# The last stage of a four-layer model: products on a spare bank, one bias product per tile, turns two tiles ahead, smaller routing groups, weights split during routing

### Which function is being tuned?

```python
def _L1_ffn_ref(x, router_w, router_b, expert_w, expert_b):   # x is layer-normed
    logits = jnp.einsum('bsd,ed->bse', x, router_w) + router_b
    probs = jax.nn.softmax(logits, axis=-1)
    weights = jnp.max(probs, axis=-1)
    top1 = jnp.argmax(probs, axis=-1)
    y_all = jnp.einsum('bsd,eod->bseo', x, expert_w) + expert_b
    y = jnp.take_along_axis(y_all, top1[:, :, None, None], axis=2)[:, :, 0, :]
    return y * weights[:, :, None]
...
x = x + _L1_ffn_ref(_layernorm(x, axis=-1), ...)
```

### What does the change do?

Six things change, all in the last stage. (1) When the table is there and the scatter of sequence 59 has landed, PE makes 28 bf16 products of 512 columns into a bank that nothing reads, ahead of the first tile. (2) The bias is held as its high part and its rest on two partitions, and one product takes the place of two. (3) Three buffers stand in place of two for the normalized tile, its transposes and the result, and transposes run two tiles ahead; the ring of tiles has 10 places in place of 6. (4) Routing groups have 4 pairs (8 sequences) in place of 8 pairs. (5) The weights are split between the pairs of the routing, not in `prepare`. (6) The choice, the weights and the addresses of a group come at the next 0th, 1st and 2nd pair, and `places` at the 1st.

```diff
-    GROUP = 8
+    GROUP = 4
...
-    NB = 6
+    NB, NT = 10, 3
+    WARM = 28
...
-        bias_hi, bias_lo = sb("bias_hi", [1, E, C], F32R), sb("bias_lo", [1, E, C], F32R)
-        one = sb("one", [1, P], F32R)
+        bias = sb("bias", [2, E, C], F32R)
+        minus_one = sb("minus_one", [2, P], F32R)
...
-                sp.wait_ge(M.scattered, 16 * S.n_seq)
+                sp.wait_ge(M.scattered, 16 * (S.n_seq - 1))
+                sp.wait_ge(M.scattered_most, 16)
...
-                    if p >= GROUP and p % GROUP == 4:
+                    if p >= GROUP and p % GROUP == 1:
                         places(p // GROUP - 1)
...
-                    wait(pe, M.mlo_ready, t - 1)
+                    wait(pe, M.mlo_ready, t - NT + 1)
...
-                    wait(pe, M.y_ready, t - 1)
-                    pe.matmul(y_ps[t % 2], one[:], bias(bias_hi), start=True, stop=False)
-                    pe.matmul(y_ps[t % 2], one[:], bias(bias_lo), start=False, stop=False)
+                    wait(pe, M.y_ready, t - NT + 1)
+                    pe.matmul(y_ps[t % NT], minus_one[:], bias[:, bass.ds(e, 1), :].rearrange("p e c -> p (e c)"),
+                              start=True, stop=False)
...
                 pe.wait_ge(M.bias_split, 1)
+                pe.wait_ge(M.wlo_ready, E)
+                pe.wait_ge(M.scattered_most, 16)
+                for _ in range(WARM):
+                    pe.matmul(spare, ones16[:], chosen[:].rearrange("p g s e -> p (g s e)"), start=True, stop=True)
                 turn_m(0)
+                turn_m(1)
                 for t in range(TILES):
-                    if t + 1 < TILES:
-                        turn_m(t + 1)
+                    if t + 2 < TILES:
+                        turn_m(t + 2)
                     times_w(t)
...
+                def round_w(e):
+                    act.activation(W.hi[:, :, e, :], W.raw[:, e], ACT.Copy).then_inc(M.whi_ready, 1)
...
-                    if p % GROUP == 2 and p > GROUP:
+                    if p % GROUP == 0 and p:
                         act.wait_ge(M.logits_ready, p // GROUP)
                         act.activation(exp[:], logit[:], ACT.Exp).then_inc(M.exp_done, 1)
+                    if 10 <= p < 10 + 2 * E and p % 2 == 0:
+                        round_w((p - 10) // 2)
...
+                def rest_w(e):
+                    dve.wait_ge(M.whi_ready, e + 1)
+                    tt(W.lo[:, :, e, :], W.raw[:, e], W.hi[:, :, e, :].bitcast(F32), ALU.subtract).then_inc(M.wlo_ready, 1)
...
+                    if g >= 0 and p % GROUP == 0:
+                        choose(g)
                     if g >= 0 and p % GROUP == 1:
-                        choose(g)
-                    if g >= 0 and p % GROUP == 3:
                         weigh(g)
-                    if g >= 0 and p % GROUP == 5:
+                    if g >= 0 and p % GROUP == 2:
                         address(g)
+                    if 11 <= p < 11 + 2 * E and p % 2 == 1:
+                        rest_w((p - 11) // 2)
+                    if p == 9:
+                        split_bias()
...
-                prepare(nc, S, "W4", [(W.hi[:, :, e, :], W.lo[:, :, e, :], raw[:, e]) for e in range(E)], norms=1,
-                        starts=(lambda sp: sp.dma_start(S.bias_row[:], a["expert_b"]).then_inc(bias_loaded, 16),
-                                lambda sp: sp.wait_ge(bias_loaded, 16)))
-                routed_experts(nc, S, "M4", W, R, out)
+                prepare(nc, S, "ln4", norms=1)
+                routed_experts(nc, S, "M4", W, R, a["expert_b"], out)
```

More of the change, by code:

```diff
@@ L172, in layouts @@
     columns = {**a, "L1_ffn_router_w": a["L1_ffn_router_w"].T}
-    expert_b = np.concatenate([a["L1_ffn_expert_b"].reshape(1, E * C), np.ones((1, P), np.float32)], 1)
+    expert_b = a["L1_ffn_expert_b"].reshape(E * C)
     return {
@@ L1639, in mixture_mlp, with routed_experts @@
         clear(nc, own_sems)
-def routed_experts(nc, S, L, W, R, out_dram):
+def routed_experts(nc, S, L, W, R, bias_dram, out_dram):
     NP = S.n_seq // 2
-    GROUP = 8
+    GROUP = 4
     GS, NG = 2 * GROUP, NP // GROUP
@@ L1680, in routed_experts @@
         fill_row = sb("fill_row", [1, E])
-        bias_hi, bias_lo = sb("bias_hi", [1, E, C], F32R), sb("bias_lo", [1, E, C], F32R)
-        one = sb("one", [1, P], F32R)
+        room = S.raw[0:2, E * KT * C:].rearrange("p (n c) -> p n c", n=2)
+        bias_row, bias_hi = room[:, 0, :], room[:, 1, :].bitcast(F32R)
+        bias = sb("bias", [2, E, C], F32R)
+        minus_one = sb("minus_one", [2, P], F32R)
         tile = sb("tile", [P, NB, ROW])
-        m_normed = sb("m_normed", [P, 2, C])
-        mT = [sb("mT_hi", [P, 2, KT, P], F32R), sb("mT_lo", [P, 2, KT, P], F32R)]
+        m_normed = sb("m_normed", [P, NT, C])
+        mT = [sb("mT_hi", [P, NT, KT, P], F32R), sb("mT_lo", [P, NT, KT, P], F32R)]
         nT_ps = [S.bank[n].rearrange("p (k t) -> p k t", k=KT) for n in range(2)]
@@ L1692, in routed_experts @@
         count_ps = S.bank[6][:, 0:E]
-        mT_ps = [S.bank[n][:, 0:KT * P].rearrange("p (k t) -> p k t", k=KT) for n in range(2)]
-        y_ps = [S.bank[2 + n][:, 0:C] for n in range(2)]
-        names = ("set bias_rounded bias_split shifted meta n_ready tn_ready nhi_ready nlo_ready dots_made dots_read gate_step logits_ready exp_done "
+        mT_ps = [S.bank[n][:, 0:KT * P].rearrange("p (k t) -> p k t", k=KT) for n in (0, 1, 5)]
+        y_ps = [S.bank[2 + n][:, 0:C] for n in range(NT)]
+        spare = S.bank[7]
+        names = ("set bias_loaded bias_rounded bias_split whi_ready wlo_ready shifted meta n_ready tn_ready nhi_ready nlo_ready dots_made dots_read gate_step logits_ready exp_done "
                  "chosen_ready so_far_ready place_made place_step slots_ready weighed count_made table_step table_ready "
-                 "scattered filled m_ready mT_made mhi_ready mlo_ready y_made y_ready").split()
+                 "scattered scattered_most filled m_ready mT_made mhi_ready mlo_ready y_made y_ready").split()
         M = named(**{n: sem(n) for n in names})
@@ L1705, in _ @@
             def _(sp):
+                sp.dma_start(bias_row, bias_dram.partition_broadcast(2)).then_inc(M.bias_loaded, 16)
                 sp.wait_ge(M.set, 3)
@@ L1773, in turn_m @@
                     pe.wait_ge(M.m_ready, t + 1)
-                    wait(pe, M.mlo_ready, t - 1)
+                    wait(pe, M.mlo_ready, t - NT + 1)
                     for k in range(KT):
-                        last = pe.transpose(mT_ps[t % 2][:, k, :], m_normed[:, t % 2, k * P:(k + 1) * P], S.ident[:])
+                        last = pe.transpose(mT_ps[t % NT][:, k, :], m_normed[:, t % NT, k * P:(k + 1) * P], S.ident[:])
                     last.then_inc(M.mT_made, 1)
@@ L1781, in times_w @@
                     pick = lambda w, k: w[:, k, bass.ds(e, 1), :].rearrange("p e c -> p (e c)")
-                    bias = lambda w: w[:, bass.ds(e, 1), :].rearrange("p e c -> p (e c)")
-                    wait(pe, M.y_ready, t - 1)
-                    pe.matmul(y_ps[t % 2], one[:], bias(bias_hi), start=True, stop=False)
-                    pe.matmul(y_ps[t % 2], one[:], bias(bias_lo), start=False, stop=False)
+                    wait(pe, M.y_ready, t - NT + 1)
+                    pe.matmul(y_ps[t % NT], minus_one[:], bias[:, bass.ds(e, 1), :].rearrange("p e c -> p (e c)"),
+                              start=True, stop=False)
                     pe.wait_ge(M.mlo_ready, t + 1)
                     for k in range(KT):
-                        last = mm3(pe, y_ps[t % 2], [m[:, t % 2, k, :] for m in mT],
+                        last = mm3(pe, y_ps[t % NT], [m[:, t % NT, k, :] for m in mT],
                                    [pick(w, k) for w in (W.hi, W.lo)], False, k == KT - 1)
@@ L1828, in norm_m @@
                     act.wait_ge(loaded[b], 16 * (t // NB + 1))
-                    wait(act, M.mT_made, t - 1)
-                    act.activation(m_normed[:, t % 2, :], tile[:, b, 0:C], ACT.Identity, bias=tile[:, b, C:C + 1],
+                    wait(act, M.mT_made, t - NT + 1)
+                    act.activation(m_normed[:, t % NT, :], tile[:, b, 0:C], ACT.Identity, bias=tile[:, b, C:C + 1],
                                    scale=tile[:, b, C + 1:C + 2]).then_inc(M.m_ready, 1)
@@ L1834, in round_m @@
                     act.wait_ge(M.mT_made, t + 1)
-                    wait(act, M.y_made, t - 1)
-                    act.activation(mT[0][:, t % 2], mT_ps[t % 2], ACT.Copy).then_inc(M.mhi_ready, 1)
+                    wait(act, M.y_made, t - NT + 1)
+                    act.activation(mT[0][:, t % NT], mT_ps[t % NT], ACT.Copy).then_inc(M.mhi_ready, 1)
                 norm_m(0)
+                norm_m(1)
                 for t in range(TILES):
-                    if t + 1 < TILES:
-                        norm_m(t + 1)
+                    if t + 2 < TILES:
+                        norm_m(t + 2)
                     round_m(t)
@@ L1935, in _, with split_bias @@
```

(26 more changed lines are left out.)

### Where does the old version spend its time?

The page is one execution under the profiler, slowest core; times in us unless marked ns, Lnnn a source line. Parts: engine busy times, 40 slices in busy tenths (PEclk is TensorE's granted clock), DMA queues, the critical chain, the costliest instruction groups (busy, mean ns, idle before and its releaser), DMA issues. The chain is left out here.

```text
span 3477.7 us, 86101 instructions
## 1 busy us (share of the span) xinstructions
PE 3121.1 (90%) x27032; PEld 2675.1 (77%) x27032; DVE 2660.7 (77%) x6901; ACT 1785.5 (51%) x6607; POOL 1454.3 (42%) x1620
## 2 busy tenths in 40 slices
PE   3999999698898898889599999999899999978498
PEld 2777777487777777778599999999777777757376
DVE  5888888688888888888577777777688888863232
ACT  3777777544443343444344444444377777764132
POOL 1544544355555555555322222222144544433433
PEclk9999999799999999999799999999999999985555
DMA  5000000000000000000100000000100000001332
GB/s 189 17 15 12 15 15 9 24 32 8 9 9 8 9 9 9 8 9 10 33 13 9 12 12 9 12 9 7 40 17 12 15 15 15 9 13 50 100 98 74
DMA packets 55911, 85.93 MB, mean 25 GB/s; under 512 B 6783, under 2 KB 42624, under 8 KB 55041
## 3 DMA queue, kind: packets, MB, share of 16 engines
q1 hardware_dynamic: 47202, 65.65, 5.9%
q0 software_dynamic: 6528, 16.92, 1.3%
q10 hardware_dynamic: 2080, 2.10, 0.2%
HBM read 57.21 MB, written 28.48 MB: 25 GB/s over the span
## 5 line engine op out<-in xcount | busy, mean ns | idle before, releaser
L536 ACT ACTIVATE L_probs<-bank,L_neg_max 128x128 f32<-128x128 f32 x2048 | 720.2, 388 | 269.3 <-DVE L_neg_max L613 269.3
L536 ACT ACTIVATION_READ_ACCUMULATOR L_probs<-bank,L_neg_max 128x1 f32 x2048 | 467.9, 228 | 0.0
L67 PE MATMUL bank<-W_hi,M_nT_hi 128*128 128x384 f32 x1024 | 379.9, 371 | 76.6 <-DVE M_qkv L1203 70.9
L619 DVE COPY L_probsT<-bank 128x512 f32<-128x512 f32 x512 | 351.6, 687 | 125.3 <-PE bank L442 122.2
L1503 ACT ACTIVATE M_inter<-bank 128x512 f32<-128x512 f32 x256 | 152.9, 597 | 433.4 <-PE bank L69 433.4
L613 DVE TENSOR_REDUCE L_neg_max<-bank 128x4 f32<-128x512 f32 x512 | 327.7, 681 | 32.3 <-PE bank L433 32.3
L68 PE MATMUL bank<-W_hi,M_nT_lo 128*128 128x384 f32 x1024 | 346.9, 339 | 0.0
L69 PE MATMUL bank<-W_lo,M_nT_hi 128*128 128x384 f32 x1024 | 346.5, 338 | 0.0
L442 PE MATMUL bank<-constants,L_probs 128*128 128x128 f32 x2048 | 331.5, 284 | 14.7 <-ACT L_probs L536 6.4
L1551 DVE TENSOR_TENSOR M_inter_lo<-M_inter,M_inter_hi 128x512 fp32r<-128x512 f32 x256 | 185.0, 723 | 187.1 <-ACT M_inter_hi L1504 180.5
L1329 POOL TENSOR_TENSOR M_qkv_odd<-M_qkv_odd,M_qkv_part 128x384 f32<-128x384 f32 x192 | 193.7, 1009 | 291.7 <-ACT M_qkv_part L1089 291.7
(11 more groups left out here) (304 smaller groups left out, 9578.7 us busy)
## 6 DMA issues: line engine op xcount, KB each, us to landing
L_ctx_in<-in_ctx SPq DMA_DIRECT2D x64, 256.0 KB, 2.6
M_tile<-M_sorted SPq DMA_DIRECT2D x72, 130.0 KB
raw_weights<-in_weights SPq DMA_DIRECT2D x2, 4096.0 KB, 13.6
hs<-M_hs SPq DMA_DIRECT2D x64, 128.0 KB, 1.7
M_hs<-hs SPq DMA_DIRECT2D x32, 256.0 KB, 2.6
x_all<-in_x SPq DMA_DIRECT2D x6, 1024.0 KB, 7.7
M_sorted<-M_fill SPq DMA_DIRECT2D x16, 130.0 KB
x_all<-in_x ACTq DMA_DIRECT2D x2, 1024.0 KB, 15.2
```

The costliest lines, as they stand in the source:

```text
L67: pe.matmul(out, left[0], right[0], start=first, stop=False)
L536: last = act.activation(probs[:, k % 2, i, :], score_bank[u][:, i, :], ACT.Exp, bias=neg_max[:, u, i:i + 1], scale=-1.0, accum_out=sums[:, ...
L619: dve.tensor_copy(probsT[:, k % 2], pT_ps).then_inc(pT_ready, 1)
```

### How fast was the old version?

| what | value |
|---|---|
| time, median of 3 runs | 3457.23 us (3455.21 to 3459.33) |
| the profiled execution's own time | 3479.61 us |
| its span in the profile | 3477.7 us |
| busy share of the span: PE, DVE, ACT, POOL | 90%, 77%, 51%, 42% |
| granted TensorE clock, mean of the span | 0.93 |
| last product of the layer before, first product of the routing | in the windows 3100 to 3105 us and 3115 to 3120 us |
| PE busy from 3240 to 3260 us (no product) | 0.00 us |
| tile loop, first and last slices | from about 3269 us to about 3467 us |

### What was predicted before the run?

Where the change acts, PE was taken to bound the kernel at the low clock. 3457 less 88 us for the tile loop and 8 us net ahead of it gave 3361 us, with a range of 3325 to 3422 us.

### What happened to the run time?

Run time went down by 2.8%.

| | before | after |
|---|---|---|
| time, median of 4 runs | 3456.72 us | 3358.61 us |
| ratio to before, 95% interval | | 0.9717 (0.9701 to 0.9734) |
| tile loop in the trace, first transpose to the end of the last product | 3269.06 to 3466.52 us: 197.5 us | 3235.69 to 3349.08 us: 113.4 us |
| the profiled execution's own time, and its span | 3479.61 us, 3477.7 us | 3363.55 us, 3361.7 us |
| fillers behind the experts' rows, time of their issue | 24.50 us | 8.12 us |

The change took 98 us off by the medians. The two profiled executions lie 116 us apart, and 84 us of that are in the tile loop. The profiled execution of the kernel before took 22.9 us more than its median, and the excess lies ahead of the loop: its routing (first transpose to last router product) took 103.2 us and its fillers 24.50 us, where two kernels of the experiments with the same routing show 85.8 us and 8.81 us.

The account below looks back on a forecast made before the run.

Parts of the forecast that it names:

- 88 us forecast for the loop: Tile loop: 72 tiles at 1.5 us, 108 us in all instead of 196 us, so 88 us less.
- The spare products raise it for the loop: Last stage: the 28 spare products, its densest work, were expected to raise the clock shortly before the rows land.
- That the clock can rise under dense products: Near 650 us the clock fell to 0.80 in a thin window; five microseconds of dense products brought back 1.00.
- One product of ten is worth up to 20 us at the low clock, and nothing more at the high one: Tile loop: dropping one product saves up to 0.27 us per tile, 20 us; at the high clock inside the 1.5 us.
- The tile at the high clock, 1.5 us and 108 us in all: Tile loop at the risen clock: 1.5 us per tile in place of 2.72 us, 108 us in place of 196 us.
- The floor by POOL's indirect transfers, 1.26 us per tile: Tile loop: back-to-back transfers take 0.96 + 0.30 = 1.26 us, so 72 outputs need at least 91 us.
- PE's gaps for reading the expert's address don't shrink with the clock: Tile loop: a second reason the loop would not speed up by half of its time; no size given.
- A net gain of 8 us ahead of the loop: Before the loop: split weights save about 6 us, smaller groups a few; fillers and more group chains limit the net.
- The fillers do stay on the path: Ahead of the loop: fillers, issued over 24.5 us after the table, were expected to stay on the path.
- The strongest way to the other side: Fillers delay rows, clock falls back, loop gains only 20 us, routing costs over 30 us: 3470 us; slower given 0.05.
- a low clock alone: Case where the loop stays at the low clock without the over 30 us routing cost: about 3425 us.

### Why was the prediction right, and where its reasons were not?

The forecast was 3361 us; 3358.61 us was measured. The main effect stands: the tile loop went from the 1.2 GHz level of TensorE's clock (granted clock 0.50) to the 2.4 GHz level (1.00), and from 197.5 us to 113.4 us in the traces, 84 us less. Its cause is the single bias product per tile together with the ring of 10 tiles: the kernel before with these two parts alone took 3373.10 us, 83 us less than unchanged, with a loop of 110.6 us. The prediction gave the credit to the spare products, and that step failed. That the number came out to within 3 us all the same was luck: the loop could raise the clock without them, and two errors of size offset each other, 88 us forecast for the loop and 8 us for the rest where 84 us and about 14 us were measured.

**The spare products raise it for the loop: wrong.** They were taken for the densest work of the stage, to raise the clock shortly before the rows land. They did raise it, to 1.00, but ended 3.3 us before the first tile, and the loop began at 0.50. The changed kernel without them took 3356.44 us, as fast as with them. What raises the clock is the loop itself, with one bias product per tile where two were: with two again, and all else as changed, the loop stayed at 0.50 for all of its 198.3 us and the kernel took 3447.47 us, 89 us more.

**That the clock can rise under dense products: right here, on a weak sign.** The sign was a stretch near 650 us in the kernel before, where the clock fell and came back after five microseconds in which PE's row was full. (The 0.80 read there is a mean of the two levels; the next window shows 0.52.) But in the tile loop of the same kernel PE's row was as full for 175 us, and the level stayed at 0.50. A full row was no sign of a rise.

**One product of ten is worth up to 20 us at the low clock, and nothing more at the high one: wrong in kind.** By its own time it is worth 2.73 - 2.51 = 0.22 us per tile, 16 us. But it decides whether the clock rises. At the low clock the loop with ten products takes 2.73 us per tile and stays there for all 72 tiles; the loop with nine takes 2.51 us and left the low level 9 to 14 us after its first transposes in each of the six kernels that had it, and again after a pause. PE's busy row reads full at the low level in both.

The Trainium skill's page "TensorE: Matmul & The Clock Gate", section "Part 1: The HAM clock gate", says that "the default state is throttled, and activity releases the throttle". This case's traces agree that the level follows the work, but PE's busy row does not show which work releases it: the loop before showed 175 us of 175 us busy at 0.50.

**What the prediction did not name: the ring.** It spoke of ten places nowhere, and they are the second half of the gain. With the single bias product alone the kernel before took 3412.75 us: the clock rose, but rows came late (in 72 us of the loop ACT waited for them 29 times, 30.2 us in all), PE paused, and the clock fell again. With the ring of 10 beside it ACT waited once, for 0.2 us, and the kernel took 3373.10 us. In the changed kernel, going back to 6 places alone gave 3442.83 us. Nor does the ring do without the single bias product: the changed kernel with two bias products has all ten places. The same page's section "A second HAM failure mode: psum-queue depth-cycling" tells of a loop in which short idles between groups of products make the clock go to and fro; with the ring of 6 the traces show the same to and fro (windows at 0.67, 0.82 and 1.00 in turn), but here the idles come from late rows, not from PSUM.

**The tile at the high clock, 1.5 us and 108 us in all: right in size.** It took 1.44 us, 103 us for 72 tiles; the first 10 us at the low clock and one pause with a fall of the clock make up the 113.4 us. The floor by POOL's indirect transfers, 1.26 us per tile, was not reached: POOL sat idle for 0.45 us before each output in the steady part of the loop, where 0.30 us was the least. The other reason given, that PE's gaps for reading the expert's address don't shrink with the clock, is not borne out: the idle time of the weight loads ahead of the tile's bias product, the first with a looked-up address, was 0.33 us at 0.50 and 0.17 us at 1.00.

**A net gain of 8 us ahead of the loop: too small.** Against the kernel with only the single bias product and the ring, 3373.10 us, the rest of the change gives 14.5 us by the medians. In the two profiled executions, 9.9 us apart, the stretches ahead of the loop give 11.4 us, and the loop itself is 2.8 us longer. The terms: from the last product of the layer before to the routing's first transposes 14.6 us became 9.5, 5.1 us off where the weights were expected to give 6; the routing went from 85.8 to 93.8 us, so more group chains and the weights within it cost 8 us; and from the routing's end to the first tile 40.6 us became 26.3, 14.3 us off where "a few" were expected from smaller groups. Which part of the change moved which stretch was not tried alone. The fillers do stay on the path, with less than the 24.5 us expected: in the changed kernel they were issued in 8.12 us, and SP then waited 2.2 us for them to land and for no scatter. With the old routing and one bias product they were issued in 8.81 us, and SP then waited 13.1 us for scatters, so there the scatters were the end of that stretch. No other trace shows 24.5 us.

**The strongest way to the other side** had the clock fall before the first row, a loop that then stays low, and over 30 us lost in the routing. The first half came true: the clock did fall before the first row. It was not fatal, because the loop could raise it alone, and the routing lost 8 us. By the prediction's own terms a low clock alone gives 3457 - 20 - 8 = 3429 us, not the 3425 us that it names.

Left open: what it is about the second bias product that keeps the clock down, its few rows of weights or only the longer tile. The changed kernel with two bias products had two rows in each where the kernel before had one, and both stayed at 0.50. Both also began their loops at 0.50, so whether ten products could hold the high level if they began on it is not shown. Nor was it tried whether spare products that last until the first row would save the loop's first 10 us at the low level.

### What carries over to other kernels?

When a stage runs at the low clock with PE's row full, look for a product in its loop that can be merged into another, and for what makes the loop pause; taking one away can be worth far more than its own time (here 89 us, for a product whose own time is 16 us in 72 tiles). Products that only raise the clock were wasted here, because they ended before the real work began: read the granted clock in windows of 2 us at the first real product, and run the kernel once without them. A faster loop asks more of its buffers: a ring that was long enough at 2.73 us per tile was too short at 1.44 us, and the pauses took much of the gain back through the clock.

### What did the runs show of the hardware that was not expected?

The granted clock stayed at 0.50 through a loop of 197 us in which PE was busy for 196.2 us, and with one product of ten taken out it left that level 9 to 14 us after the loop's start. After the spare products' end at 3232.4 us it was back at 0.50 by 3236 us. A pause of 1.2 us for rows at 3329 us, in a loop that was up, was followed by about 7 us at the low level. Shorter pauses left it up: in the kernel before with the single bias product alone, PE was busy for only 1.5 to 1.7 us of every 2 us from 3266 to 3278 us, with pauses of up to 0.6 us, at 1.00 throughout; a pause of 2.1 us then brought the clock down.
